# Other pairs' first products among the mixes, P1 kept by ScalarE, scores turned and folded in one product, weights loaded later

**Profile.** One profiled execution on the slowest core, in us unless ns is written; L12 is line 12 of the kernel. 1 busy time (PEld: TensorE's weight loads), 2 busy tenths in 40 slices (PEclk: granted clock), 3 DMA queues, 4 the chain that ended last, 5 costly groups with the idle time before them and its releaser, 6 DMA issues.

```text
span 252.1 us, 3177 instructions
## 1 busy us (share of the span) xinstructions
PE 218.0 (86%) x1124; PEld 185.7 (74%) x1124; DVE 186.7 (74%) x250; ACT 70.4 (28%) x108; POOL 134.8 (53%) x98
## 2 busy tenths in 40 slices
PE   6896846899989809968499999999999999999990
PEld 6785835798978708746378888888888888888890
DVE  7356254399999996899969999956836836839475
ACT  2264530233334070583012222222222222223100
POOL 1442300129265382599328967966966966964300
PEclk9799788999999977999679999999999999999996
DMA  4799999301000100000405635434324323332422
GB/s 133 230 317 385 313 370 367 99 1 42 3 0 0 46 0 0 0 0 35 134 0 196 215 134 180 154 126 133 118 83 127 123 86 125 125 125 95 160 83 84
DMA packets 17184, 31.17 MB, mean 124 GB/s; under 512 B 4176, under 2 KB 4432, under 8 KB 17168
## 3 DMA queue, kind: packets, MB, share of 16 engines
q1 hardware_dynamic: 16560, 29.90, 34.3%
q10 hardware_dynamic: 608, 1.07, 1.4%
HBM read 22.57 MB, written 8.39 MB: 123 GB/s over the span
## 4 chain that ended last, share of the span: by engine, by line
PE 56%; DVE 28%; SPq 5%; issue 5%; DMA 4%; ACT 1%; DVEq 0%
PE bank L911 52%; DVE y_all L592 5%; DVE y_lo L370 4%; DVE t_raw L622 4%; PE bank L845 3%; DMA mix_w<-cond_w_dram 3%; SPq L257 2%; DVE t_lo L612 2%; DVE hits L607 2%; DVE b_lo L612 2%; SPq L253 1%; SPq L245 1%; DMA subj_i<-subjects_dram 1%; DVE bank L647 1%; ACT y_hi L471 1%
## 5 line engine op out<-in xcount | busy, mean ns | idle before, releaser
L391 POOL TENSOR_TENSOR y_lo<-y_all,y_hi 128x512 fp32r<-128x512 f32 x40 | 56.2, 1405 | 40.9 <-ACT y_hi L543 40.4
L911 PE MATMUL bank<-t_hi,y_hi 128*128 128x512 f32 x128 | 51.3, 400 | 5.8 <-DVE t_lo L612 5.8
L911 PE MATMUL bank<-b_hi,y_hi 128*128 128x512 f32 (+1 forms) x96 | 38.7, 404 | 14.0 <-DVE b_lo L612 7.2
L911 PE MATMUL bank<-t_lo,y_hi 128*128 128x512 f32 x128 | 50.8, 397 | 0.0
L911 PE MATMUL bank<-t_hi,y_lo 128*128 128x512 f32 x128 | 50.7, 396 | 0.0
L543 ACT ACTIVATE y_hi<-y_all 128x512 fp32r<-128x512 f32 x40 | 25.2, 631 | 82.1 <-PE bank L911 82.1
L370 POOL TENSOR_TENSOR y_lo<-y_all,y_hi 128x1024 fp32r<-128x1024 f32 x8 | 19.0, 2378 | 51.9 <-ACT y_hi L471 51.9
L845 PE MATMUL bank<-mix_w,y_all 128*128 128x128 f32 x256 | 35.0, 295 | 4.9 <-DMA mix_w<-cond_w_dram 2.8
L845 PEld LDWEIGHTS bank<-mix_w,y_all 128*128 128x128 f32 x256 | 33.6, 209 | 6.8 <-DMA mix_w<-cond_w_dram 3.1
L911 PE MATMUL bank<-b_lo,y_hi 128*128 128x512 f32 (+1 forms) x96 | 38.2, 398 | 0.0
L911 PE MATMUL bank<-b_hi,y_lo 128*128 128x512 f32 (+1 forms) x96 | 38.0, 396 | 0.0
(11 more groups left out here) (94 smaller groups left out, 293.0 us busy)
## 6 DMA issues: line engine op xcount, KB each, us to landing
y_all<-x_dram SPq DMA_DIRECT2D x15, 512.0 KB, 6.2
y_all<-x_dram SPq DMA_DIRECT2D x26, 256.0 KB, 3.1
out_dram<-y_all SPq DMA_DIRECT2D x23, 256.0 KB, 2.1
b_raw<-ffn_w_dram SPq DMA_DIRECT2D x4, 1024.0 KB, 6.5
mix_w<-x_dram SPq DMA_DIRECT2D x8, 256.0 KB, 3.1
out_dram<-mix_w SPq DMA_DIRECT2D x8, 256.0 KB, 2.0
mix_w<-cond_w_dram SPq DMA_DIRECT2D x32, 16.0 KB, 4.1
cond_bias<-ffn_b_dram ACTq DMA_DIRECT2D x2, 256.0 KB, 4.3
```

The source lines that it names most:

```text
L391: pool.tensor_tensor(lo, left_source(product), hi.bitcast(F32), ALU.subtract).then_inc(left_lo, 1)
L911: mm = pe.matmul(bank[:, columns], a[:, c, :], b[:, c, columns], start=(c == 0 and m == 0), stop=(c == HC - 1 and m == 2))
```

**Old kernel.**

| what | value |
|---|---|
| median time | 255.29 us (255.13 to 255.82, 3 runs) |
| profiled execution: its time, its span | 253.94 us, 252.1 us |
| busy in the span: PE, PEld, DVE, ACT, POOL | 86%, 74%, 74%, 28%, 53% |
| mean granted clock of TensorE | 0.945 |
| from 50 to 60 us: PE, DVE, POOL busy | 10.00, 9.40, 4.48 us |
| from 60 to 100 us: PE, DVE, POOL busy | 31.75, 37.78, 21.71 us |
| from 100 to 130 us: PE, DVE, POOL busy | 23.37, 26.74, 18.38 us |
| from 130 to 160 us: PE, DVE, POOL busy | 30.00, 28.64, 23.82 us |
| from 160 to 240 us: PE, DVE, POOL busy | 80.00, 50.97, 54.72 us |
| granted clock from 90 to 100 and from 120 to 130 us | 0.66, 0.66 |
| median from issue to landing: load of a C11 block, its store | 3.1, 2.0 us |

**Task.**

```python
def _L0_cond_ref(x, subjects, weights, biases):          # x (32, 64, 1024)
    w = weights[subjects]                                # (32, 64, 64)
    b = biases[subjects]
    out = jnp.einsum('bct,bcd->bdt', x, w)
    return out + jnp.transpose(b, (0, 2, 1))

def _L0_ffn_ref(input, weight, bias, centroids, assignments):   # 2048 rows, 1024 x 1024 weight, 64 centroids
    x = input.reshape(-1, shape[-1])
    dots = jax.nn.softmax(x @ centroids.T / 0.1, axis=-1)
    hits = dots > 0.01
    query_sel = jnp.any(hits, axis=1)
    cluster_sel = jnp.any(hits, axis=0)
    row_sel = cluster_sel[assignments]
    dense = x @ weight.T + bias
    return jnp.where(query_sel[:, None] & row_sel[None, :], dense, 0)

x = x + _L0_ffn_ref(_L0_cond_ref(x, itok, cond_weights, cond_biases), ...)
```

**Patch.** The four pairs whose P1 and P2 stand between the mixes are 2, 4, 5 and 6 in place of 1, 3, 5 and 6, and the first of them comes two tiles later. P1 and P2 of pair 7 move ahead of the first P7. P1 is copied from PSUM to SBUF by ScalarE with no bias; before, VectorE added the bias to it on its way. The bias is instead added to P2's bank and, once more in each pair, to that of C21, and the difference of the two halves of the bias is no longer made. The scores are turned by a product with a matrix of two stacked identities, which also adds the two halves, so the reduction that did this is gone. The weight blocks B11, B21, B12 and B22 are loaded after tiles 5, 6, 9 and 11 (before 3, 4, 7 and 10), and splits, sums, loads and stores of blocks are put in another order. The last pair is 3, not 4.

```diff
-PAIR_ORDER = [1, 3, 5, 6, 7, 0, 2, 4]
-PRODUCTS = [(p, s) for s in (1, 3, 5, 6) for p in ("P1", "P2")]
-PRODUCTS += [(p, s) for p in ("P6", "P5", "P7", "P4", "P3") for s in (1, 3)]
-for _s, _t in ((5, 7), (6, 0), (7, 2), (0, 4)):
+PAIR_ORDER = [2, 4, 5, 6, 7, 0, 1, 3]
+PRODUCTS = [(p, s) for s in (2, 4, 5, 6) for p in ("P1", "P2")]
+PRODUCTS += [("P6", 2), ("P6", 4), ("P5", 2), ("P5", 4), ("P1", 7), ("P2", 7)]
+PRODUCTS += [(p, s) for p in ("P7", "P4", "P3") for s in (2, 4)]
+for _s, _t in ((5, 0), (6, 1), (7, 3)):
     PRODUCTS += [("P6", _s), ("P5", _s), ("P7", _s), ("P1", _t), ("P4", _s), ("P3", _s), ("P2", _t)]
...
+TAKEN = [(step, s) for s in (2, 4, 5, 6) for step in ("B2", "C11")]
+TAKEN += [("EV", 2), ("EV", 4), ("W5", 2), ("X", 2), ("W5", 4), ("X", 4), ("B2", 7), ("C11", 7), ("EU", 2), ("EU", 4),
+          ("C22", 2), ("Q4", 2), ("C21", 2), ("C22", 4), ("Q4", 4), ("C21", 4), ("C12", 2), ("C12", 4)]
+FINISHED = [("C11", 6), ("C11", 2), ("C11", 4), ("C11", 7), ("C22", 2), ("C21", 2), ("C11", 5), ("C22", 4), ("C21", 4),
+            ("C12", 2), ("C12", 4)]
+for _s, _t in ((5, 0), (6, 1), (7, 3)):
...
+        def e1_of(s):
+
+            n = PAIR_ORDER.index(s) % 5
+            return late[:, n - 1, :] if 1 <= n <= 3 else more[:, n // 4, :]
...
-                if i == 3:
+                if i == 5:
                     load_w("B11")
-                if i == 4:
+                if i == 6:
                     load_w("B21")
-                if i == 7:
+                if i == 9:
                     load_w("B12")
-                if i == 10:
+                if i == 11:
                     load_w("B22")
...
             store("C11", 6)
-            load_c11(1)
-            load_c22(1)
-            load_c22(3)
-            store("C11", 1)
-            load_c11(3)
-            load_c21(1)
-            load_c21(3)
-            load_c12(1)
-            load_c12(3)
-            store("C22", 1)
-            store("C11", 3)
+            load_c11(2)
+            store("C11", 2)
+            load_c11(4)
+            store("C11", 4)
+            load_c11(7)
+            load_c22(2)
+            load_c22(4)
+            store("C11", 7)
             load_c11(5)
-            store("C21", 1)
-            store("C22", 3)
-            store("C21", 3)
-            store("C12", 1)
-            store("C12", 3)
+            load_c21(2)
+            load_c21(4)
+            load_c12(2)
+            load_c12(4)
+            store("C22", 2)
+            store("C21", 2)
             store("C11", 5)
-            for s, t in ((5, 7), (6, 0), (7, 2), (0, 4)):
+            load_c11(0)
+            store("C22", 4)
+            store("C21", 4)
+            store("C12", 2)
+            store("C12", 4)
+            for s, t in ((5, 0), (6, 1), (7, 3)):
...
                 lower(pool, i, y_lo_even)
-                if i in (8, 12):
-                    s = 1 if i == 8 else 3
-                    pool.wait_ge(y_lo_odd, s + 1)
-                    make_s1(s)
-                    make_s3(s)
-                if i in (10, 14):
-                    s = 1 if i == 10 else 3
-                    make_s2(s)
-                    make_s4(s)
-
+                if i == 10:
+                    pool.wait_ge(y_lo_odd, 3)
+                    make_s1(2)
+                    make_s3(2)
+                if i == 12:
+                    make_s2(2)
+                    make_s4(2)
+                if i == 14:
+                    pool.wait_ge(y_lo_odd, 5)
+                    make_s1(4)
+                    make_s3(4)
+                    make_s2(4)
 
             pool.wait_ge(y_lo_odd, PAIRS)
-            lower_left(("P6", 1))
-            lower_left(("P6", 3))
-            lower_left(("P5", 1))
-            lower_left(("P5", 3))
+            lower_left(("P6", 2))
+            lower_left(("P6", 4))
+            lower_left(("P5", 2))
...
+            make_s4(4)
+            lower_left(("P5", 4))
+            lower_left(("P1", 7))
             make_s1(5)
-            lower_left(("P7", 1))
+            lower_left(("P2", 7))
             make_s3(5)
-            lower_left(("P7", 3))
+            lower_left(("P7", 2))
...
+                    act.activation(prob[:, k, :], folded[:, k, :], ACT.Exp, bias=minus_max[:, k:k + 1]).then_inc(exp_ready, 1)
+
+            def keep_e1(s):
+                n = PAIR_ORDER.index(s)
+                if n == 4:
+
+                    act.wait_ge(added, ADDED_AT["C11", PAIR_ORDER[0]])
+                if n >= 5:
+
+                    act.wait_ge(taken, TAKEN_AT["C12", PAIR_ORDER[n - 5]])
+                act.wait_ge(product_done, AT["P1", s] + 1)
+                act.activation(e1_of(s), bank_of("P1", s)[:, :], ACT.Copy).then_inc(e1_kept, 1)
...
                 if i == 4:
-                    act.wait_ge(y_kept, 4)
                     load_ffn_bias(0)
+                if i == 6:
                     act.wait_ge(w_loaded["B11"], 16)
                     round_w("B11")
-                if i == 5:
+                if i == 7:
+                    load_ffn_bias(1)
                     act.wait_ge(w_loaded["B21"], 16)
                     round_w("B21")
...
             scores_from_psum(6)
-            upper_left(("P6", 1))
+            upper_left(("P6", 2))
+            exponentials(6)
+            upper_left(("P6", 4))
             scores_from_psum(7)
-            exponentials(6)
-            upper_left(("P6", 3))
+            keep_e1(6)
             exponentials(7)
-            upper_left(("P5", 1))
-            upper_left(("P5", 3))
+            upper_left(("P5", 2))
 
             act.wait_ge(scored, PAIRS)
             round_w("T4")
-            upper_left(("P7", 1))
-            round_w("B22")
+            upper_left(("P5", 4))
+            upper_left(("P1", 7))
+            upper_left(("P2", 7))
             act.wait_ge(w_diff["T3"], 2)
             act.wait_ge(spread, 2)
             round_w("T3")
-            for product in SPLITS[SPLIT_AT["P7", 1] + 1:]:
+            upper_left(("P7", 2))
+            round_w("B22")
+            for product in SPLITS[SPLIT_AT["P7", 2] + 1:]:
+
+                before = PRODUCTS[AT[product] - 4]
+                if before[0] == "P1":
+                    keep_e1(before[1])
                 upper_left(product)
...
             def centre(n):
                 dve.wait_ge(scores_turned, n + 1)
-                dve.tensor_reduce(scores[:, :, :], ps_score[:, 0:2 * P].rearrange("p (g a k) -> p g k a", a=2, k=K),
-                                  AX.X, ALU.add).then_inc(summed, 1)
-                dve.wait_ge(summed, n + 1)
-                dve.tensor_reduce(minus_max[:, :], scores[:, :, :], AX.X, ALU.max, negate=True).then_inc(max_ready, 1)
+                dve.tensor_reduce(minus_max[:, :], folded, AX.X, ALU.max, negate=True).then_inc(max_ready, 1)
...
+            dve.wait_ge(ident_ready, 1)
+            dve.tensor_tensor(fold[:, :], ident[:, 0:K], ident[:, K:P], ALU.add).then_inc(fold_ready, 1)
...
             def keep_c11(s):
-                dve.wait_ge(taken, TAKEN_AT["E1", s])
-                dve.tensor_tensor(more[:, 1 + PAIR_ORDER.index(s), :], product_of("P2", s), e1_of(s), ALU.add).then_inc(taken, 1)
+                bank = product_of("P2", s)
+                dve.tensor_tensor(bank, bank, ffn_bias[:, 0:BANK], ALU.add).then_inc(taken, 1)
+                dve.wait_ge(taken, TAKEN_AT["B2", s])
+                dve.wait_ge(e1_kept, KEPT_AT[s])
+                dve.tensor_tensor(more[:, 1 + PAIR_ORDER.index(s), :], bank, e1_of(s), ALU.add).then_inc(taken, 1)
 
             def finish_kept_c11(s):
                 finish(more[:, 1 + PAIR_ORDER.index(s), :], "C11", s)
 
             def sum_c11(s):
                 bank = product_of("P2", s)
-                dve.wait_ge(taken, TAKEN_AT["E1", s])
+                dve.tensor_tensor(bank, bank, ffn_bias[:, 0:BANK], ALU.add).then_inc(taken, 1)
+                dve.wait_ge(taken, TAKEN_AT["B2", s])
+                dve.wait_ge(e1_kept, KEPT_AT[s])
                 dve.tensor_tensor(bank, bank, e1_of(s), ALU.add).then_inc(taken, 1)
...
                 dve.wait_ge(s_made["S4"], PAIR_ORDER.index(s) + 1)
-                dve.wait_ge(taken, TAKEN_AT["E1", s])
+                dve.wait_ge(e1_kept, KEPT_AT[s])
                 dve.tensor_tensor(left_of(s, 0, 0), product_of("P6", s), e1_of(s), ALU.add).then_inc(taken, 1)
...
                 bank = product_of("P4", s)
                 dve.wait_ge(taken, TAKEN_AT["EU", s])
                 dve.tensor_tensor(bank, bank, left_of(s, 1, 0), ALU.add).then_inc(taken, 1)
+                dve.wait_ge(taken, TAKEN_AT["Q4", s])
+                dve.tensor_tensor(bank, bank, ffn_bias[:, 0:BANK], ALU.add).then_inc(taken, 1)
                 finish(bank, "C21", s)
...
                 n = i // 2 - 2
-                add_cond_bias(i)
-                if i == 6:
+                if i == 8:
                     split_w("B21", 0)
                     split_w("B21", 1)
+                add_cond_bias(i)
                 centre(n)
```

(170 more changed lines are left out.)

29 lines of the change are left out of this document (10 added, 19 removed).

**Estimate beforehand.** The prediction took TensorE's arrival at its unbroken stretch from 130 us as the bound, its earlier idle time hanging on VectorE: 255.3 - 8 + 1.5 + 0.7 = 249.5 us, range 244.5 to 254 us.

**Outcome.** The kernel now needs 3.0% less time.

The changed kernel takes 248.24 us in the median of four runs (247.31 to 251.84); the kernel before took 255.56 us beside it (255.13 to 256.02). The ratio is 0.9701 with a 95% interval of 0.9647 to 0.9754, so the kernel is about 3% faster, 7.6 us by the ratio (6.3 to 9.0).

The account below looks back on a forecast made before the run.

Parts of the forecast that it names:

- The wait of 6.9 us for P1's bank goes: Before 100 us, TensorE's 6.9 us wait for P1 of pair 6 goes, as ScalarE's copy frees the bank early.
- Two products fill the wait for T3, 5.5 us: Ahead of T3's low half, a 5.8 us wait, P1 and P2 of pair 7 now stand: 24 matmuls, 5.5 us.
- The wait of 7.2 us for B11 and B21 goes: Before 100 us, this TensorE wait goes, but pays only by letting tiles come sooner, as products move into the crowded stretch.
- VectorE loses 5.1 us of work (reductions and bias difference), gains about 3 us from tiles that come sooner, and that bounds the stage near 8 us: From 60 to 100 us, VectorE is nearly full; 5.1 us less work and perhaps 3 us gained bound this stage's gain.
- GpSimd and the turns of C11 cost 1.5 us: GpSimd's extra work ahead of P7 and C11's shared buffer for pairs 2, 4, 7 may stall VectorE: 1.5 us together.
- The added bias on C21 costs 0.7 us in the tail: In the tail, whose chain runs through VectorE without a break, C21's extra bias addition costs 0.7 us.
- The slower outcome, 257 us by stalls of VectorE from 130 to 160 us: VectorE stalls in two or three C11 turns and holds TensorE's banks: 257 us; chance of slower by over 0.3%, 0.10.

**Why the prediction was right, and which of its terms were not.**

The prediction was 249.5 us, in 244.5 to 254; measured were 248.24 us. That the time falls, and by about this much, held. The terms behind it held in part, and that their sum came within 1.3 us is in part luck: work taken off VectorE, which carried most of the forecast, turned out to be worth little or nothing.

**The main cause** has two parts, each shown by runs. First, P1's PSUM bank is free when TensorE comes for it: in the kernel before, with nothing changed but VectorE's addition on P1 of pair 5 moved ahead of T4's difference, the time was 251.67 us, 3.5 us less (2.1 to 4.8); in the changed kernel, with VectorE taking P1, it was 256.14 us when it did so late and 247.25 us when in time. Second, P1 and P2 of pair 7 are done while TensorE would otherwise wait for T3: with them put back behind P7 in the changed kernel (and the C22 blocks finished first) it took 252.30 us for 248.24. By their ratios that is 3.5 and 4.1 us (1.9 to 6.3), 7.6 us together; and the changed kernel without the second part, at 252.30 us, is 3.6 us faster than the kernel before, as the first part alone is. That the two fill the 7.6 us exactly is not shown: the intervals are wide, and P1's banks freed late or in time are worth 9.2 us inside the changed kernel by the ratios (6.4 us by the traces, without what loads made). No run puts back the choice of the early pairs (2 and 4 for 1 and 3) or the first product two tiles later, so their share is open.

- *The wait of 6.9 us for P1's bank goes.* Right, but how it pays was left out: the prediction saw it as TensorE's idle time only. TensorE's queue is in order, and products that wait for a bank hold up the score products and mixes that VectorE needs next. When VectorE took P1 again, late, the reduction that makes the query mask, which always stands at the same place in VectorE's order, came at 107.6 us in place of 98.5 and the kernel took 256.14 us; when VectorE took it in time, the mask came at 98.4 us and the kernel took 247.25 us. That ScalarE does the copy was no part of the gain that can be measured.
- *Two products fill the wait for T3, 5.5 us.* Right. With them behind P7 the wait was 11.7 us, for 3.8 us in the changed kernel, and T3 came 0.8 us sooner, so they gained 4 us net.
- *The wait of 7.2 us for B11 and B21 goes.* Only in part: 4.1 us of it stayed. At 55 us VectorE had 3.8 us more work behind it than before (32.79 us busy for 28.95), and still 2.4 us more with the weights loaded as before (31.39), so the later loads explain the smaller part of it.
- *VectorE loses 5.1 us of work (reductions and bias difference), gains about 3 us from tiles that come sooner, and that bounds the stage near 8 us.* This step failed, though its 8 us, less 1.5 us for GpSimd and C11, was near the 7.4 us by which TensorE finished sooner. With the reductions back the kernel took 248.10 us; with the weight loads as before, 248.88 us; with the bias difference back (among the changes of P1 by VectorE in time), 247.25 us. None of these can be told from 248.24 us by their times, whose differences are known to some 2.5 us; in the traces the reductions moved the mask by 0.02 us and the loads by 0.6 us. VectorE did come 9.1 us sooner to the query mask, with 4.5 us less work and 4.6 us less waiting ahead of it, and gave 7.7 us of it back before T3, mostly since T4 and C11 of pair 2 now stand ahead.
- *GpSimd and the turns of C11 cost 1.5 us.* GpSimd's part shows ahead of P7: T3's two halves took 2.32 and 2.18 us where a half takes 1.22 us with GpSimd idle, 1.2 us more in all than before the change. The turn shows, as 2.4 us of VectorE's waits for the load of C11 of pair 7, but behind T3's split. In the changed kernel B22 is split 2.1 us before P3 needs it, so it cost TensorE nothing there. It did cost where T3 was split first: that kernel waited 6.2 us for B22 and took 250.52 us.
- *The added bias on C21 costs 0.7 us in the tail.* Right: 0.71 us in the chain, and the tail grew from 11.6 to 12.4 us.
- *The slower outcome, 257 us by stalls of VectorE from 130 to 160 us,* did not come. VectorE was busy for 28.46 of the 30 us there, and TensorE for 29.99.

The work of the reductions was hidden in VectorE's waits: with them back VectorE was busy for 2.2 us more ahead of the mask and idle for 2.2 us less. What stays open is the share of the new early pairs, and the fold's net effect on the time, which is within the measurement; it also costs TensorE something (32 matmuls of 0.27 us for 16).

**What to carry to other kernels.**

Where one engine's queue is in order, what a wait for a buffer costs cannot be read from its length, if work that the releasing engine needs stands behind it: here a wait of 6.9 us taken away gave 3.5 us, and waits of 8.1 us brought back cost 9.2 us by the ratios, 6.4 us by the traces. Look for two engines that wait for each other in turn, and free the buffer one step sooner before giving the work to another engine. Move work that has its operands into a wait that cannot be shortened. When the engine that sets a stretch has a queue, making one operand sooner only helps as far as the next one in that queue is not pushed back, as T3 and B22 were here.

**What the runs showed of the hardware.**

The low part of a quarter-block, 128 x 1024 from two SBUF operands, takes VectorE between 1.2 and 2.3 us. In the changed kernel, T3's first half in VectorE's timeline, and the GpSimd operation that was running when it began:

```profile
116.26 2.32 DVE L651 TENSOR_TENSOR t_lo<-b_raw,t_hi 128x1024 fp32r<-128x1024 f32 x1
```

```profile
115.75 1.74 POOL L433 TENSOR_TENSOR y_all<-y_all 128x512 f32<-128x512 f32 x1
```

GpSimd ends at 117.49 us and VectorE at 118.58 us, 1.09 us later: it did not run at half its rate, it stood until GpSimd was done. In the kernel with the fold undone the same half, begun at 117.56 us while GpSimd was idle (from 116.30 to 118.87 us), took 1.22 us. The Trainium skill, SBUF — State Buffer, section "SBUF: two separate sides", says just this: a VectorE operation with two SBUF inputs and a GpSimd operation that reads SBUF take the shared port pair in turn, for a whole instruction each; the trace agrees. It makes a count of operations a poor measure here. T3 came sooner with 3.3 us more work in VectorE's queue.

TensorE started its 128 x 512 matmuls 0.227 us apart at the higher of its two clock levels (2.4 GHz) and 0.427 us apart at the lower (1.2 GHz), after a long wait. Behind the 6.9 us wait of the kernel before, nine of them came at the slow pace, 1.8 us that no wait shows; the granted clock of the stretch from 90 to 100 us was 0.66.
